# A fused attention pair on one core: the norm's scale folded into the weights, one epsilon added in PSUM, one plain batch, and new instruction orders

## The diff under test

The scale vector of the group norm no longer multiplies rstd: A gets it on both sides (its rows by the vector, its columns by a product that lays the vector out along a row), wvo gets it on its rows, and the biases use the unscaled matrices or get their own factor. For the first set of statistics (batch 0) epsilon comes in as a second product into the gather's PSUM bank. Only batch 0 is plain; batch 1 is split. The PSUM banks and the order of instructions on every engine are new, and many halves and copies are given to another engine.

```diff
-    PLAIN = 2
+    PLAIN = [0]
+    EPS_SETS = [0]
+    BQ_SET = len(STAT_SETS)
...
+            def make_eps():
+                pool.memset(eps_rows[:, :], 0.0).then_inc(pool_set, 1)
+                pool.wait_ge(pool_set, 1)
+                pool.memset(eps_rows[:, 0:P - P % 3].rearrange("p (h k) -> p h k", k=3)[:, :, 2], EPS * (L // 2) / GC).then_inc(eps_ready, 1)
...
-                pool.tensor_scalar(bq_scaled[:, :], vec_from(BQ), SCALE, None, ALU.mult).then_inc(bq_ready, 1)
+                pool.tensor_scalar(spread[:, BQ_SET, 0:1], vec(BQ), SCALE, None, ALU.mult).then_inc(bq_ready, 1)
...
-                act.activation(a_full[:, :], square(A_PS), ACT.Copy, scale=SCALE).then_inc(a_ready, 1)
+                act.activation(a_plain[:, :], square(A_PS), ACT.Copy, scale=SCALE).then_inc(a_ready, 1)
...
-                act.activation(wvo[:, :], square(WVO_PS), ACT.Copy).then_inc(wvo_ready, 1)
+                act.activation(wvo_plain[:, :], square(WVO_PS), ACT.Copy).then_inc(wvo_plain_ready, 1)
+            def wvo_scaled():
+                act.activation(wvo[:, :], square(WVO_PS), ACT.Copy, scale=vec(GNS)).then_inc(wvo_ready, 1)
...
+            def a_scaled():
+                dve.scalar_tensor_tensor(out=a_full[:, :], in0=square(GR_PS), scalar=vec(GNS), in1=a_plain[:, :],
+                                         op0=ALU.mult, op1=ALU.mult).then_inc(a_scaled_ready, 1)
+            def h_norm(b):
+                dve.tensor_scalar(hT[:, b, :], xT_all[:, b, :], mv[:, b, 0:1], rstd[:, b:b + 1], ALU.subtract,
+                                  ALU.mult).then_inc(h_ready, 1)
-            def set_scales(n):
-                a, z = STAT_SETS[n]
-                dve.tensor_tensor(gn_a[:, a:z], rstd[:, a:z], vec(GNS).to_broadcast([P, z - a]),
-                                  ALU.mult).then_inc(scales_ready, 1)
+            def h_high(b):
+                dve.tensor_copy(hT_hi[:, b, :], hT[:, b, :]).then_inc(h_hi_ready_dve, 1)
+            def k_copy(b, n=1):
+                dve.tensor_copy(several(k_exp, b, n), wide(KTR_PS[b], n)).then_inc(k_ready_dve, 1)
-            def x1T_low(b):
-                dve.tensor_tensor(x1T_lo[:, b, :], x1T[:, b, :], x1T_hi[:, b, :].bitcast(F32),
-                                  ALU.subtract).then_inc(x1T_lo_ready_dve, 1)
...
+            def eps_first(n):
+                pe.matmul(square(GATHER_PS[n]), same_group[:, :], eps_rows[:, :], start=True, stop=False).then_inc(eps_done, 1)
             def gather(n):
-                pe.matmul(square(GATHER_PS[n]), same_group[:, :], spread[:, n, :], start=True, stop=True).then_inc(gather_done, 1)
+                pe.matmul(square(GATHER_PS[n]), same_group[:, :], spread[:, n, :], start=n not in EPS_SETS,
+                          stop=True).then_inc(gather_done, 1)
+            def scale_rows():
+                pe.matmul(square(GR_PS), vec(GNS).to_broadcast([P, C]), ident[:, :], start=True, stop=True).then_inc(gr_done, 1)
```

```diff
             dve.wait_ge(rstd_ready, 1)
-            set_scales(0)
-            dve.wait_ge(x_in[7], 16)
-            channel_stats(7)
-            dve.wait_ge(scales_ready, 1)
-            h_norm(0)
+            h_norm(0)
+            dve.wait_ge(x_in[5], 16)
+            channel_stats(5)
```

More of the change, by code:

```diff
@@ L97, in build @@
         banks = [ctx.enter_context(nc.psum_tensor(f"bank{n}", [P, 512], F32)) for n in range(8)]
[L98 to L101, removed]
+        A_PS = 1
+        AB_PS = 4
+        WVO_PS = 1
+        VB_PS = 4
         YB_PS = 0
[L103 to L115, removed]
+        GR_PS = 2
+        GATHER_PS = [0, 3, 6, 2, 3]
+        U_PS = [5, 6, 4, 2, 3, 1, 7, 7]
+        S_PS = [7, 5, 6, 1, 4, 3, 4, 5]
+        VAL_PS = [5, 3, 1, 2, 6, 0, 0, 2]
+        ATT_PS = [0, 5, 6, 6, 3, 1, 2, 6]
+        KT_PS = [2, 1, 0, 0, 2, 0, 0, 3]
+        QT_PS = [2, 5, 2, 3, 1, 6, 7, 4]
+        V_PS = [2, 6, 7, 6, 7, 4, 0, 3]
+        KTR_PS = [1, 7, 4, 5, 7, 2, 6, 5]
+        CTX_PS = [7, 3, 1, 6, 5, 3, 6, 4]
+        M_PS = [0, 5, 1, 3, 0, 4, 5, 2]
+        Y_PS = [4, 2, 0, 7, 6, 3, 7, 1]
+        REST_PS = 7
         def vec(n):
@@ L295, in _ @@
             pool.wait_ge(veps_ready, 3)
-            set_rstd(2)
+            set_rstd(3)
+            pool.wait_ge(h_hi_ready_dve, 2)
+            h_low(2)
+            pool.wait_ge(h_hi_ready_act, 1)
+            h_low(3)
+            pool.wait_ge(h_hi_ready_act, 2)
+            h_low(4)
             pool.wait_ge(veps_ready, 4)
-            set_rstd(3)
-            pool.wait_ge(s_inv_ready, 1)
+            set_rstd(4)
             normal_probs(0)
[L301 to L307, removed]
+            pool.wait_ge(h_hi_ready_act, 3)
+            h_low(7)
             pool.wait_ge(s_inv_ready, 2)
@@ L319, in _ @@
+            x1T_low(2)
+            pool.wait_ge(x1T_ready, 3)
             x1_plus_bias(1)
[L320 to L323, removed]
+            pool.wait_ge(x1T_hi_ready_act, 2)
+            x1T_low(1)
             pool.wait_ge(qinv_ready, 1)
             q_normal(0)
+            pool.wait_ge(x1T_ready, 4)
+            x1_plus_bias(3)
+            pool.wait_ge(x1T_hi_ready_act, 3)
+            x1T_low(3)
@@ L349, in _ @@
             pool.wait_ge(qmax_ready, 5)
             q_shift(5)
-            pool.wait_ge(x1T_ready, 7)
+            pool.wait_ge(x1T_hi_ready_act, 5)
+            x1T_low(4)
+            pool.wait_ge(qinv_ready, 3)
+            q_normal(3)
+            pool.wait_ge(x1T_hi_ready_act, 6)
+            x1T_low(6)
+            pool.wait_ge(x1T_ready, 8)
             x1_plus_bias(7)
-            pool.wait_ge(x1T_hi_ready_act, 5)
+            pool.wait_ge(qinv_ready, 4)
+            q_normal(5)
+            pool.wait_ge(x1T_hi_ready_act, 7)
@@ L354, in _ @@
             x1T_low(7)
[L355 to L356 removed]
             pool.wait_ge(qmax_ready, 6)
[L358 removed]
+            q_shift(4)
+            pool.wait_ge(qinv_ready, 5)
+            q_normal(2)
             pool.wait_ge(qmax_ready, 7)
@@ L473, in _ @@
             s_exp(4)
+            h_high(6)
+            act.wait_ge(smax_ready, 5)
+            s_exp(3)
+            act.wait_ge(x1T_ready, 1)
+            x1T_high(0)
+            act.wait_ge(v_done, 1)
+            v_copy(0)
+            pT_copy(1)
+            act.wait_ge(u_done, 7)
+            u_high(6)
+            act.wait_ge(smax_ready, 6)
+            s_exp(5)
+            act.wait_ge(pT_done, 4)
+            pT_copy(4)
+            val_copy(6)
+            act.wait_ge(pT_done, 5)
+            pT_copy(3)
@@ L474, in _ @@
+            act.wait_ge(qsh_ready_dve, 1)
+            q_exp(0)
+            act.wait_ge(v_done, 2)
+            v_copy(2)
+            act.wait_ge(x1T_ready, 3)
+            x1T_high(1)
             act.wait_ge(kmax_ready, 1)
             k_exp_t(0)
-            h_high(7)
+            act.wait_ge(smax_ready, 7)
+            s_exp(6)
+            act.wait_ge(x1T_ready, 4)
+            x1T_high(3)
+            act.wait_ge(qT_done, 2)
+            q_bias(1)
+            act.wait_ge(pT_done, 6)
+            pT_copy(5)
@@ L477, in _ @@
+            act.wait_ge(u_done, 8)
+            u_high(7)
+            act.wait_ge(qT_done, 3)
+            q_bias(2)
+            act.wait_ge(v_done, 3)
+            v_copy(1)
+            k_exp_t(2)
+            act.wait_ge(qsh_ready_pool, 1)
+            q_exp(1)
+            act.wait_ge(x1T_ready, 5)
+            x1T_high(5)
+            act.wait_ge(qT_done, 4)
+            q_bias(3)
             act.wait_ge(val_done, 8)
             val_copy(7)
-            h_high(6)
-            v_copy(0)
@@ L532, in _ @@
-            act.wait_ge(v_done, 5)
-            v_copy(5)
-            act.wait_ge(pT_done, 7)
-            pT_copy(3)
-            act.wait_ge(qT_done, 5)
-            q_bias(5)
+            act.wait_ge(smax_ready, 8)
+            s_exp(7)
+            act.wait_ge(pT_done, 7)
+            pT_copy(6)
+            act.wait_ge(m_done, 1)
+            m_copy(0)
+            q_bias(5)
+            act.wait_ge(qsh_ready_dve, 2)
+            q_exp(2)
+            act.wait_ge(kmax_ready, 3)
+            k_exp_t(1)
@@ L538, in _ @@
+            act.wait_ge(qsh_ready_pool, 2)
+            q_exp(3)
+            act.wait_ge(x1T_ready, 6)
+            x1T_high(4)
+            act.wait_ge(ktr_done, 2)
+            k_copy(1)
             act.wait_ge(pT_done, 8)
             pT_copy(7)
+            act.wait_ge(x1T_ready, 7)
+            x1T_high(6)
+            act.wait_ge(qsh_ready_pool, 3)
+            q_exp(5)
+            act.wait_ge(v_done, 4)
+            v_copy(6)
+            act.wait_ge(qT_done, 6)
+            q_bias(4)
@@ L540, in _ @@
+            act.wait_ge(x1T_ready, 8)
+            x1T_high(7)
+            act.wait_ge(qT_done, 7)
+            q_bias(6)
+            act.wait_ge(m_done, 2)
+            m_copy(1)
             act.wait_ge(ktr_done, 3)
@@ L558, in _ @@
+            act.wait_ge(kmax_ready, 5)
+            k_exp_t(3)
+            act.wait_ge(ktr_done, 4)
+            k_copy(4)
```

(315 more changed lines are left out.)

973 lines of the change are left out of this document (359 added, 614 removed).

## What the kernel has to compute

```python
def _L0(x, ...):                     # single-head attention, residual
    h = group_norm(x, gn_scale, gn_bias)          # 32 groups of 4 channels, eps 1e-5
    q, k, v = h @ wq + bq, h @ wk + bk, h @ wv + bv
    attn = softmax(q @ k.T * c ** (-0.5))
    return (attn @ v) @ wo + bo + x

def _L1(x, ...):                     # linear attention, 8 heads of 16 channels
    q, k, v = split(x @ w_qkv + b_qkv)
    q = softmax(q, axis=-1)                       # over the 16 channels of a head
    k = softmax(k, axis=-2)                       # over the 256 tokens
    context = einsum('nelk,neld->nekd', k, v)
    out = einsum('nekd,nelk->neld', context, q) @ w_out + b_out
    return x + out * sigmoid(gamma) + beta
```

## Where the time went without the edit

| | before |
|---|---|
| median of 3 runs | 61.57 us (61.06 to 61.93) |
| the profiled execution | 62.16 us, span 60.3 us |
| TensorE (PE) busy | 54.2 us (90%) |
| VectorE (DVE) busy | 53.4 us (89%) |
| ScalarE (ACT) busy | 36.9 us (61%) |
| GpSimd (POOL) busy | 34.6 us (57%) |
| granted clock of TensorE | 1.0 in every slice |
| chain that ended last | PE 44%, DVE 38%, DMA 7% |
| one hT_lo, uT_lo, q shift on DVE | 619, 458, 671 ns |
| one float32r copy (x1T_hi), one 128 x 256 copy from PSUM (v) on DVE | 269, 379 ns |
| one epsilon sum (one batch), one scale product on DVE | 134, 136 to 155 ns |

### Its profile

The page is one execution under the profiler, slowest core; times in us unless marked ns, Lnnn a source line. Parts: engine busy times, 40 slices in busy tenths (PEclk is TensorE's granted clock), DMA queues, the critical chain, the costliest instruction groups (busy, mean ns, idle before and its releaser), DMA issues.

```text
span 60.3 us, 1137 instructions
## 1 busy us (share of the span) xinstructions
PE 54.2 (90%) x365; PEld 49.4 (82%) x365; DVE 53.4 (89%) x172; ACT 36.9 (61%) x119; POOL 34.6 (57%) x59
## 2 busy tenths in 40 slices
PE   4999959799899999998799999999999999999800
PEld 4969939599599999885799999997988989999500
DVE  3367769999999999999999999999999999999920
ACT  1713006069577099998453799996729999954100
POOL 4885308724999400999070967499589209870000
PEclk9999999999999999999999999999999999999999
DMA  0689710000000000000000000000202000000383
GB/s 0 190 259 290 238 70 0 0 0 0 5 0 11 0 0 0 0 5 0 0 0 0 0 0 11 0 0 0 87 0 87 0 0 0 0 0 16 127 268 126
DMA packets 2742, 2.70 MB, mean 45 GB/s; under 512 B 304, under 2 KB 2608, under 8 KB 2736
## 3 DMA queue, kind: packets, MB, share of 16 engines
q1 hardware_dynamic: 2592, 2.49, 12.8%
q10 hardware_dynamic: 144, 0.14, 0.7%
HBM read 1.58 MB, written 1.05 MB: 44 GB/s over the span
## 4 chain that ended last, share of the span: by engine, by line
PE 44%; DVE 38%; DMA 7%; SPq 5%; issue 1%
PE bank L1100 7%; DMA xT_all<-in_x 7%; PE bank L1121 6%; PE bank L1045 5%; DVE neg_smax L648 5%; SPq L169 5%; PE bank L1105 5%; DVE hT L628 4%; PE bank L1046 4%; PE bank L1047 4%; PE bank L1094 4%; PE bank L1129 4%; DVE vals L642 3%; PE bank L1116 3%; DVE y_all L724 3%; PE bank L1126 3%
## 5 line engine op out<-in xcount | busy, mean ns | idle before, releaser
L256 POOL TENSOR_TENSOR probs<-probs,s_inv 128x512 f32<-128x512 f32 x7 | 7.8, 1115 | 4.9 <-DVE s_inv L651 4.9
L394 ACT ACTIVATE probs<-bank,neg_smax 128x256 f32<-128x256 f32 x16 | 7.4, 473 | 3.4 <-DVE neg_smax L648 3.3
L1100 PE MATMUL bank<-probsT,vals 128*128 128x256 f32 x32 | 8.2, 384 | 0.0
L271 POOL TENSOR_TENSOR q<-q,q_max 128x256 f32<-128x256 f32 x7 | 4.3, 623 | 5.6 <-DVE q_max L692 5.5
L1045 PE MATMUL bank<-x1T_hi,w_hi 128*128 128x256 f32 x16 | 5.8, 362 | 0.6 <-DVE x1T_lo L676 0.6
L1100 PEld LDWEIGHTS bank<-probsT,vals 128*128 128x128 f32 x32 | 5.6, 189 | 0.6
L602 DVE BATCH_NORM_STATS2 stats<-xT_all 128x6 f32<-128x256 f32 x8 | 3.2, 406 | 2.8 <-DMA xT_all<-in_x 2.8
L267 POOL TENSOR_TENSOR q<-q,q_inv 128x256 f32<-128x256 f32 x8 | 4.9, 621 | 1.1 <-DVE q_inv L702 1.0
L648 DVE TENSOR_REDUCE neg_smax<-bank 128x2 f32<-128x512 f32 x8 | 5.4, 680 | 0.0
L250 POOL TENSOR_TENSOR rstd<-mv,neg_half 128x2 f32<-128x2 f32 (+1 forms) x5 | 3.4, 676 | 3.4 <-DVE mv L620 3.4
L264 POOL TENSOR_TENSOR y_all<-x1T,y_bias 128x256 f32<-128x256 f32 x6 | 3.8, 631 | 2.4 <-DVE x1T L669 2.3
(11 more groups left out here) (118 smaller groups left out, 179.3 us busy)
## 6 DMA issues: line engine op xcount, KB each, us to landing
xT_all<-in_x SPq DMA_DIRECT2D x8, 128.0 KB, 3.2
out_y<-y_all SPq DMA_DIRECT2D x8, 128.0 KB, 1.8
one_s<-in_w_one SPq DMA_DIRECT2D x1, 256.0 KB, 4.0
qk_s<-in_w_qk ACTq DMA_DIRECT2D x1, 134.0 KB, 2.8
vo_s<-in_w_vo SPq DMA_DIRECT2D x1, 128.0 KB, 3.9
```

Of the source, the lines that this page charges most:

```text
L256: pool.tensor_tensor(probs[:, b, :, :], probs[:, b, :, :], s_inv[:, b, :].unsqueeze(2).to_broadcast([P, J, L]), ALU.mult).then_inc(pn_read ...
L394: e = act.activation(probs[:, b, j, :], full(S_PS[b])[:, j, :], ACT.Exp, bias=neg_smax[:, b, j:j + 1], accum_out=s_sum[:, b, j:j + 1])
L1100: m = pe.matmul(wide(ATT_PS[b]), vals[:, b, k, :], probsT[:, b, k, :], start=(k == 0), stop=(k == J - 1))
```

## Timing with the edit

The edit saved 3.5% of the run time.

The kernel after takes 59.39 us (median of 4 runs, 59.30 to 59.55), the kernel before 61.61 us beside it: 2.2 us less, ratio 0.9651 with a 95% interval of 0.9577 to 0.9724.

What follows compares the result with a forecast made beforehand. VectorE and TensorE were taken to bound the kernel together. VectorE's net relief of about 2.9 us, of which 2.4 was expected to reach the end, gave 61.57 - 2.4 = 59.2 us, range 57.5 to 61.3.

Steps and rivals of the forecast that it cites:

- What bounds the kernel: Whole kernel: VectorE's early feeding of TensorE sets the end in the first half, TensorE's own backlog in the second.
- The low halves of x1T: On VectorE: four low halves of x1T leave it, 4 x 0.738 us, part of 5.9 us in all.
- The value copies: On VectorE: four value copies leave it, 4 x 0.401 us, part of 5.9 us in all.
- The scale products and the epsilon: On VectorE: five scale products and one epsilon leave it, about 0.8 us more.
- The net relief: On VectorE: work lost minus work gained, about 2.9 us less, some 2 of them in the first half.
- The first scores about 1 us sooner: At the head: first h no longer stands behind the last x; part is lost to TensorE's wait for weights.
- The rival that GpSimd or ScalarE hands on late: Late low halves and value copies give back 2.4 us, second-half idle time 1.4: 63.0 us; chance of slower 0.11.

## Afterwards

### Why the prediction was right, and where its terms were off

The forecast was 59.2 us, 2.4 us less than before; measured were 59.39 us, 2.2 us less. The main cause of the outcome is that VectorE, which hands TensorE its operands, lost work and an early wait. Its busy time fell from 53.4 to 51.3 us, and putting back single pieces of what it lost, in the new kernel, costs most of the gain in three cases: four low halves of x1T 1.5 us, the scale products and one epsilon 1.3 us, the wait for the last x ahead of the first h (with zeros keeping TensorE's clock up) 1.4 us. Four value copies cost only 0.4 us. These prices were measured one at a time and sum to more than the 2.2 us gained, so they overlap or are partly offset by what the change adds, and no share of the gain can be given to each.

The end followed VectorE's busy time more closely than the work moved. The value copies (1.6 us of work) raised its busy time by 0.5 us and the end by 0.4; the low halves (1.9 us) by 1.4 and 1.5; the scale products and epsilon (about 2.0 us) by 1.3 and 1.3; unread work (2.7 us) by 2.2 and 1.9 early, by 1.6 and 1.3 late. That the forecast number came so close is in part luck: the relief was put at 2.9 us, of which a part was to be lost on the way; VectorE's busy time fell by 2.1 us, and the end came 2.2 us sooner.

- **What bounds the kernel** (VectorE feeds TensorE in the first half, TensorE's backlog sets the end): right for the head. With 2.7 us of unread work added to VectorE between 11.7 and 23.2 us the new kernel took 61.27 us, 1.9 more, and every later x1T kept the delay. The sharp division into halves did not hold: the same work added between 32 and 46 us still cost 1.3 us, and with the four low halves put back TensorE waited for one of them as late as 45.4 us. Between 10 and 54 us VectorE is busy for 43.9 of 44 us in the kernel before and 42.9 in the kernel after. So it bounds nearly the whole span, together with TensorE.
- **The low halves of x1T** (4 of 0.738 us, the largest term): the mechanism was right, the size not. Put back on VectorE in the new order they took 0.47 us each, 1.9 us, and the end moved by 1.5 us. The 0.738 us each of the kernel before held waiting: its slowest one ran from 27.69 to 28.94 us while a GpSimd normalisation ran from 27.44 to 28.66.
- **The value copies** (4 of 0.401 us): the step that was valued too high. Put back on VectorE, and so off ScalarE, they cost 0.4 us for 1.6 us of work. In that order the eight h took 1.0 us less, so 0.4 us is not the price of the copies alone.
- **The scale products and the epsilon** (0.8 us): valued too low for the new order. Put back, with TensorE's early work kept, the five products took about 1.9 us and the end came 1.3 us later.
- **The net relief** (2.9 us): 2.1 us by the busy times. The step that was left out is what the new order does to work that stays on VectorE: the eight h rose from 0.406 to 0.556 us each, 1.2 us in all. The sum also left out one high half of x1T that VectorE no longer makes (0.27 us). Several of the h run beside a GpSimd operation; the slowest ran from 16.51 to 17.46 us, a GpSimd normalisation from 16.26 to 17.30, while the one at 8.57 us, with GpSimd idle, took 0.34 us.
- **The first scores about 1 us sooner**: 2.2 us (9.7 instead of 11.9 us). The wait for weights that was to take part of it back did not come: TensorE's wait ahead of the first u, 0.99 us, ends with h. In the kernel before, batch 0's chain brought forward in one order that was tried gained nothing: it took 62.28 us against 61.21, as VectorE then waited 0.97 us for the first scores and the second h came no sooner than 11.8 us.
- **The rival that GpSimd or ScalarE hands on late** did not come about: the chain of the new kernel runs on TensorE from 18.3 us, and the low halves of x1T on GpSimd took 0.77 us each without holding it up. Of TensorE's listed waits behind 4 us, 1.7 us in all, each ends with VectorE.

The windows from 10 to 54 us, first before, then after (busy us by engine: TensorE, its weight loads, VectorE, ScalarE, GpSimd; granted clock, DMA share, GB/s):

```profile
10.00:54.00 44.00, 42.72 (x310) 39.28 (x309) 43.89 (x138) 32.75 (x109) 28.85 (x40) 1.00 0.02 7
10.00:54.00 44.00, 43.22 (x325) 40.31 (x324) 42.85 (x133) 36.52 (x117) 30.54 (x42) 1.00 0.03 11
```

How VectorE and GpSimd hold each other up can be read from one timeline. First the kernel before, then the new kernel with the four low halves put back on VectorE (start us, us, engine, line, operation).

```profile
27.44 1.22 POOL L256 TENSOR_TENSOR probs<-probs,s_inv 128x512 f32<-128x512 f32 x1
27.69 1.25 DVE L676 TENSOR_TENSOR x1T_lo<-x1T,x1T_hi 128x256 fp32r<-128x256 f32 x1
```

```profile
27.16 0.69 POOL L283 TENSOR_TENSOR y_all<-x1T,y_bias 128x256 f32<-128x256 f32 x1
28.06 0.41 DVE L707 TENSOR_TENSOR x1T_lo<-x1T,x1T_hi 128x256 fp32r<-128x256 f32 x1
```

The same subtraction takes 1.25 us beside a GpSimd operation and 0.41 us when GpSimd has just ended. The Trainium skill, SBUF — State Buffer, section "Who interferes with whom", says that a VectorE instruction with two SBUF inputs contends with a GpSimd instruction that reads SBUF, and that the port pair they share is an exclusive lock; the trace agrees, as the slow one ends 0.28 us after GpSimd's.

What stays open is the share of the new instruction orders as such, of the plain second batch turned into a split one, and of the new order of the last outputs (three output sums queued at the end instead of four, 1.35 instead of 1.78 us): these were not tried by themselves. That the orders alone carry part of the gain is therefore not excluded.

### What to carry to other kernels

Where two engines are both full, price a move by what it takes off the busy time of the engine that feeds the other, and put the piece back alone to see its worth: here 1.9 us of subtractions raised that busy time by 1.4 us and cost 1.5 us, 1.6 us of copies raised it by 0.5 and cost 0.4. What else that engine does beside GpSimd can get slower or faster with the new order, so look at its total. Tiny operations on the way to the first operands deserve the same look as large ones: five of one or two columns and one epsilon sum cost 1.3 us. In an experiment that delays TensorE's first operands, keep TensorE busy with products of zeros, or the clock can change with the thing that is tested.

### What the runs showed of the hardware

- In this kernel a longer idle stretch of TensorE went with a fall of its clock. With a 2.0 us idle stretch before the first u the granted clock fell from 1.0 to 0.57 and 0.75 in the next two windows of 2.5 us (levels of 2.4 and 1.2 GHz), and the kernel took 62.53 us; with most of that stretch filled by fourteen products of zeros it stayed at 1.0 and the kernel took 60.78 us.
- The first rise of the clock moves between executions whose TensorE products are the same up to there: the distance of 128-column products halves at about 5 us in the kernel after, at about 6 us with the low halves of x1T put back, and at about 7 us with the early extra work, which itself begins only at 11.7 us. Where the epsilon product was left out it halved at 11.8 us; whether that product is the reason is not shown.
- Even a VectorE product of two columns is held up beside GpSimd: 437 ns on average with the scale products put back in the new order, 155 ns in the kernel before. The slowest took 0.81 us, from 17.57 to 18.38 us, while a GpSimd normalisation ran from 17.32 to 18.36.
